# Moving wide SBUF tiles to multiples of 128 bytes in a fused attention and gated MLP kernel

**Profiler page.** One profiled execution on the slowest core, in us unless ns is written; L12 is line 12 of the kernel. 1 busy time (PEld: TensorE's weight loads), 2 busy tenths in 40 slices (PEclk: granted clock), 3 DMA queues, 4 the chain that ended last, 5 costly groups with the idle time before them and its releaser, 6 DMA issues.

```text
span 502.7 us, 7649 instructions
## 1 busy us (share of the span) xinstructions
PE 491.7 (98%) x2224; PEld 381.6 (76%) x2224; DVE 416.9 (83%) x1218; ACT 413.1 (82%) x733; POOL 145.1 (29%) x162
## 2 busy tenths in 40 slices
PE   7899999999999999999999999999999999999995
PEld 5566676776676678888888888888888888888885
DVE  6888989989977579769779798797897977977866
ACT  5977778678656798989989889899898898998974
POOL 6445265265273002001231231212312212121022
PEclk9999999999999999999999999999999999999998
DMA  6840000000000001121230211202302112022012
GB/s 171 280 118 16 1 0 2 2 1 1 2 0 1 1 2 35 34 63 38 67 106 21 83 64 61 84 22 82 104 21 83 61 56 92 21 83 63 22 42 65
DMA packets 37530, 26.02 MB, mean 52 GB/s; under 512 B 1873, under 2 KB 32642, under 8 KB 37506
## 3 DMA queue, kind: packets, MB, share of 16 engines
q1 hardware_dynamic: 37234, 25.60, 16.2%
q10 hardware_dynamic: 272, 0.13, 0.1%
HBM read 14.43 MB, written 11.27 MB: 51 GB/s over the span
## 4 chain that ended last, share of the span: by engine, by line
PE 87%; DMA 4%; DVE 4%; ACT 3%; POOL 1%; issue 1%; SPq 1%; POOLq 0%; DVEq 0%; ACTq 0%
PE ps_h L1623 45%; PE ps_yt L1410 11%; PE ps_y L1623 5%; PE ps_u L1623 5%; PE ps_g L1623 4%; PE ps_max L1367 3%; PE ps_s L1392 3%; PE ps_s L1394 3%; DMA w_raw<-w_mlp_t_dram 2%; PE ps_prep L1342 2%; PE ps_prep L1423 2%; PE ps_t L1623 1%; PE ps_prep L1337 1%; DMA x_sb<-x_dram 1%; PE ps_max L1423 1%
## 5 line engine op out<-in xcount | busy, mean ns | idle before, releaser
L1623 PE MATMUL ps_h<-h_hi,w_hi 128*128 128x512 f32 (+1 forms) x520 | 199.2, 385 | 0.0
L1623 PE MATMUL ps_h<-h_lo,w_hi 128*128 128x512 f32 (+1 forms) x520 | 198.7, 384 | 0.0
L1623 PEld LDWEIGHTS ps_h<-h_hi,w_hi 128*128 128x128 f32 x520 | 97.7, 188 | 20.3 <-ACT h_full L725 0.2
L1623 PEld LDWEIGHTS ps_h<-h_lo,w_hi 128*128 128x128 f32 x520 | 97.7, 188 | 20.1
L473 POOL TENSOR_TENSOR ln_rstd<-ln_var,minus_half 128x8 f32<-128x8 f32 (+2 forms) x20 | 28.4, 1419 | 174.1 <-DVE ln_var L294 172.5
L1076 DVE SCALAR_TENSOR_TENSOR h_full<-ps_u,scales,gate 128x512 f32<-128x512 f32 x64 | 46.4, 746 | 35.9 <-ACT gate L714 35.9
L1410 PE MATMUL ps_yt<-probs,xa 128*128 128x512 f32 (+1 forms) x192 | 74.7, 492 | 0.1
L725 ACT ACTIVATE h_full<-ps_h,scales 128x512 f32<-128x512 f32 x64 | 44.1, 688 | 23.3 <-PE ps_h L1623 11.2
L584 ACT ACTIVATE probs<-ps_s 128x512 f32<-128x512 f32 (+1 forms) x96 | 45.2, 493 | 21.7 <-PE ps_s L1394 21.1
L1087 DVE TENSOR_TENSOR h_lo<-h_full,h_hi 128x512 fp32r<-128x512 f32 x64 | 46.1, 737 | 16.8 <-ACT h_hi L730 16.7
L523 POOL TENSOR_TENSOR x_sb<-x_sb,y_ln 128x512 f32 (+1 forms) x13 | 33.7, 2593 | 79.8 <-DVE y_ln L1106 79.8
(11 more groups left out here) (164 smaller groups left out, 936.0 us busy)
## 6 DMA issues: line engine op xcount, KB each, us to landing
x_sb<-x_dram SPq DMA_DIRECT2D x7, 512.0 KB, 3.9
y_rows<-y_blocks SPq DMA_DIRECT2D x14, 256.0 KB, 2.0
y_tok<-y_rows SPq DMA_DIRECT2D x14, 256.0 KB, 2.8
out_dram<-x_sb SPq DMA_DIRECT2D x14, 256.0 KB, 2.3
x_rows<-x_blocks SPq DMA_DIRECT2D x13, 256.0 KB, 2.0
xt_raw<-x_rows SPq DMA_DIRECT2D x13, 256.0 KB, 3.1
w_raw<-w_mlp_t_dram SPq DMA_DIRECT2D x1, 2816.0 KB, 12.4
out_dram<-x_sb SPq DMA_DIRECT2D x4, 128.0 KB, 2.1
```

The lines of the kernel that those rows point to most:

```text
L1623: ins = pe.matmul(bank, w[:, chunk, cols], h[:, k, :], start=(k == 0 and n == 0), stop=(k == len(weights) - 1 and n == len(passes) - 1))
```

**Old kernel.**

| | before |
|---|---|
| time, median of 3 | 504.04 us |
| time of the profiled execution | 504.44 us |
| span of its trace | 502.7 us |
| TensorE matmul busy | 491.7 us (98%) |
| TensorE weight load busy | 381.6 us (76%) |
| VectorE busy | 416.9 us (83%) |
| ScalarE busy | 413.1 us (82%) |
| GpSimd busy | 145.1 us (29%) |
| share of the ending chain: TensorE / DMA / VectorE / ScalarE | 87% / 4% / 4% / 3% |
| mean granted TensorE clock | 0.996 |

**Reference program.**

```python
# x: (8, 1024, 128) float32; R = 64; 16 heads that share one attention matrix; hidden width 512
def attn(h):
    latent = h @ W_basis.T
    v = h @ W_v.T + b_v
    scores = latent @ latent.T / sqrt(64)        # per batch entry, causal
    y = softmax(scores) @ v
    return y @ W_o.T + b_o

def ffn(x):                                      # every weight is -1, 0 or 1, with a scale per output
    h = silu(tlin(x, w1, s1)) * tlin(x, w2, s2)
    h = gelu(tlin(h, h1, sh1))
    h = gelu(tlin(h, h2, sh2))
    return tlin(h, w3, s3)

x = x + layernorm(attn(layernorm(x)))
x = x + layernorm(ffn(layernorm(x)))
```

**Modification.** The common tiles are put in another order. The wide ones (each a multiple of 128 bytes per partition) stand first: xn2, xt_hi, xt_lo, the three xa tiles, probs and yt_sb move in front of the narrow ones. Behind them come w_x and the two o_sb (516 and 4128 bytes per partition), then the narrow tiles of 4 to 192 bytes, then an unused tile `to_line` of 64 bytes, behind which the two scopes begin. In scope `one` the narrow w_mean moves to the end. No instruction changes.

```diff
         x_sb = sb("x_sb", [P, B * NT, C])
         w_hi = sb("w_hi", [P, WK, HID], F32R)
         w_lo = sb("w_lo", [P, WK, HID], F32R)
-        scales = sb("scales", [P, 4, KC])
-        s_down_col = sb("s_down_col", [P, 1])
         ident = sb("ident", [P, P])
         mask_own = sb("mask_own", [P, BANK], BF16)
         row_max_t = sb("row_max_t", [Q, P])
+        xn2 = sb("xn2", [P, GT, C])
+        xt_hi = sb("xt_hi", [P, 1, BANK], F32R)
+        xt_lo = sb("xt_lo", [P, 1, BANK], F32R)
+        xn = [sb(f"xa{i}", [P, NT, C]) for i in range(3)]
+        probs = sb("probs", [P, probs_cols])
+        yt_sb = sb("yt_sb", [P, T])
+        w_x = sb("w_x", [P, C + 1])
+        o_sb = [sb(f"o_sb{p}", [P, NT, C + 1]) for p in range(2)]
+        scales = sb("scales", [P, 4, KC])
+        s_down_col = sb("s_down_col", [P, 1])
         ones = sb("ones", [P, 2])
         lo_max = sb("lo_max", [P, 1])
         lo_parts = sb("lo_parts", [P, B - 1])
...
         post_rstd = sb("post_rstd", [P, NT])
         post_t = sb("post_t", [P, NT])
         minus_half = sb("minus_half", [P, NT])
-        o_sb = [sb(f"o_sb{p}", [P, NT, C + 1]) for p in range(2)]
-        xn2 = sb("xn2", [P, GT, C])
-        xt_hi = sb("xt_hi", [P, 1, BANK], F32R)
-        xt_lo = sb("xt_lo", [P, 1, BANK], F32R)
-        xn = [sb(f"xa{i}", [P, NT, C]) for i in range(3)]
-        probs = sb("probs", [P, probs_cols])
-        yt_sb = sb("yt_sb", [P, T])
-        w_x = sb("w_x", [P, C + 1])
+        sb("to_line", [P, 16])
...
             b_o_pad = sb("b_o_pad", [P, P], F32, one)
-            w_mean = sb("w_mean", [P, 1], F32, one)
             neg = sb("neg", [P, P], F32R, one)
...
             row_max = sb("row_max", [P, 2, Q], F32, one)
+            w_mean = sb("w_mean", [P, 1], F32, one)
```

**Estimate beforehand.** TensorE was taken to bound the kernel, busy all of 240 to 480 us; address effects summed to 0 to 2 us saved, 0.5 us taken, giving 503.5 us, range 498.5 to 505.3 us.

**Effect.** Change in run time: +0.63%.

The kernel became 0.6% slower: 507.35 us (median of 4 runs, 506.71 to 507.78) against 504.03 us (4 runs, 504.01 to 504.34), a ratio of 1.0063 with a 95% interval of 1.0046 to 1.0081. The profiled execution took 506.71 us, its span is 505.0 us; the one before took 504.44 us with 502.7 us.

What follows compares the result with a forecast made beforehand.

Steps and rivals of the forecast that it cites:

- TensorE alone bounds the second stage, and only the pace of its matmuls can change the time.: Between 240 and 480 us TensorE is busy all 240.00 us at clock 1.00; the diff moves only addresses, no instruction.
- The time can change only if the read of the moving operand depends on where it starts (modulo 128).: Second-stage tiles began 64 bytes past a multiple of 128, xt 32, first-stage lat 96; all now begin at a multiple.
- the sum: Whole kernel: possible savings on the xt, lat and 64-past matmuls together, 0 to 2 us, of which 0.5 us was taken.
- At 64, 32 and 96 past a multiple of 128 a matmul takes 229, 234 and 235 ns, so a start at a multiple gives time back or nothing.: Old-trace matmuls of three start residues compared; the 4 to 5 ns spread might be the start's doing, or waits or other reads.
- The xt matmuls give back about 1 us.: The 16 xt matmuls of each of 16 blocks save about 1 us if the start address causes the 4 to 5 ns.
- the great unknown: Second-stage reads starting 64 bytes past a multiple of 128: about 1,100 of them, so 1 ns each is 1.1 us.
- If the new addresses are worse, 4 ns a matmul and 508.4 us.: TensorE's reads meet those of ScalarE or VectorE more often, about 4.4 us more; slower had chance 0.16.
- this lever: New addresses changing TensorE's pace by 4 ns a matmul: 508.4 us if slower, near 499 us the other way.
- ScalarE and VectorE don't care.: The subtraction takes 684 ns from either residue, and these two engines aren't the bound, so no change from them.

**Why the prediction was wrong.**

The main cause. The second stage is bound by TensorE, and most of its matmuls are those that write ps_h: they hold a chunk of the MLP weights (w_hi) still and stream the activations (h_hi, h_lo), 64 of them in each block of 512 tokens. The change moved the activations 64 bytes further from the weights, from a distance of 64 past a multiple of 256 bytes to 128 past one, and at that distance TensorE streams these matmuls more slowly: 64 of them take 14.87 to 14.93 us instead of 14.65 us. With 14.9 - 14.65 = 0.25 us in each of some 15 blocks that is 3.8 us. The 16 matmuls of a block that stream xt, the block's input, give 0.04 us back, and the 8 of ps_y, its output, take 0.02 us more. The second stage is 3.3 us longer (332.1 against 328.8 us), and the median time as well (507.35 against 504.03 us). Three runs show that the distance does it, and neither address alone. An unused tile of 64 bytes added to the old layout gave 508.83 us. The same 64 bytes in front of the weights, with the activations at the very addresses of the slow kernel, gave 503.22 us and 14.65 to 14.67 us. With both operands moved by 64 bytes it was 507.33 us and 14.87 to 14.93 us. The new order of the tiles without the 64 bytes, which keeps the old distance, took 503.83 us. The distances are worked out from the tile sizes; no trace shows an address.

Step by step:

- *TensorE alone bounds the second stage, and only the pace of its matmuls can change the time.* Right. TensorE is busy for all of the 240 us between 240 and 480 us in both kernels, at a granted clock of 1.00, with 1047 matmuls before and 1035 after. The loss is in the pace.
- *The time can change only if the read of the moving operand depends on where it starts (modulo 128).* This is the step that failed. It looked at one of two operands, and the sum (0 to 2 us saved, 0.5 us taken) held no term at all for the matmuls that stream h, of which it counted about 1,100. The ps_h matmuls among them became 3.9 ns slower each, which is 3.8 us lost. The weights were noted as staying where they were, and so dropped out of the argument; but a tile that stays takes part in the distance when the other one moves. The modulus was wrong too. With 192 bytes of filling instead of 64 every start modulo 128 is as in the slow kernel, and the time was 500.73 us.
- *At 64, 32 and 96 past a multiple of 128 a matmul takes 229, 234 and 235 ns, so a start at a multiple gives time back or nothing.* The readings were right and the conclusion was not. The first two are streams against w_hi, at a distance of 64 and of 32 past a multiple of 256; no stream against w_hi in the old trace was at 128, where the change put h. The two matmuls at 96 past, of the first stage, couldn't speak for it: their weights and moving operand both come from the lat tiles, which lie multiples of 512 bytes apart in either layout. Their pace didn't move with the start: where the next one follows without a wait, the second ps_s matmul of a pair (512 columns) is followed after 233.7 ns before and 233.4 ns after, on average, and a ps_max matmul of 512 columns lasts 482 ns before and 483 ns after. These operands are at a remainder of 0 and yet don't reach the 227 ns of ps_h at 0. They alternate with other matmuls, and why they are slower stays open. There are also 288 matmuls on lat tiles, and not the 192 that the prediction counted, 144 of them with 512 columns; as they gave nothing back, the count didn't matter.

```profile
L1369 PE MATMUL ps_max<-lat_hh 128*128 128x512 f32 x48 | 23.0, 483 | 0.1
```

- *The xt matmuls give back about 1 us.* About right in size. By their starts in the trace the 16 of a block take 3.72 us before and 3.68 us after, 0.7 us over 16 blocks. Set beside 3.8 us for the 64 of ps_h, it was the small term that had been worked out and the large one that had been left as "the great unknown".
- *If the new addresses are worse, 4 ns a matmul and 508.4 us.* The size came out, 232.8 - 228.9 = 3.9 ns for each ps_h matmul, and that is luck: the 4 ns were the step from a remainder of 64 to one of 32, and the old trace had nothing at 128. The reason given, that TensorE's reads meet those of ScalarE or VectorE, isn't borne out: with the filling in front of the weights the pace was restored, though ScalarE and VectorE kept their second-stage tiles and their work. The tiles common to both stages moved in that run too, but moving those alone, by the new order, left the 64 matmuls at 14.65 to 14.67 us. The range ended at 505.3 us although the prediction itself named this lever, which covers 72 of a block's 88 matmuls, and gave it 508.4 us. A lever of unknown sign on the bounding engine belongs inside the range.
- *ScalarE and VectorE don't care.* Right: the subtraction that forms h_lo takes 684 ns before and after.

What it is inside TensorE that makes the distance count is argued, not shown. Weights are loaded in 194 of the 240 us in which matmuls run without a gap, so two reads of the same partitions run side by side, and a clash of the two that depends on their addresses would look like this. The pace is a strict rhythm: at the old distance the starts follow each other by 226, 229 and 232 ns over and over; at the new one by 229 and 237 to 238 ns in turn, in half of the blocks, and in a longer cycle in the others; at a multiple of 256 bytes mostly by 226 to 227 ns. The rhythm proves no cause by itself, since the work of the other engines repeats from block to block as well; what speaks for the operands are the runs that moved them. The Trainium skill, "TensorE: Matmul & The Clock Gate", Step-by-step: what each phase is for, says of the two read ports that "Loading the next tile's weights doesn't steal SBUF read bandwidth from the running matmul." No row here shows the ports. But the same float32r matmuls at the same granted clock take 227 to 233 ns by the distance between the two operands, so where the weights lie does bear on the running stream, by whatever path, and the measurement decides. The same page (Back-to-back issue gap) gives the columns divided by 2.4 plus 2.5 ns as the isolated gap of one warm matmul, which makes an estimate of 216 ns for 512 columns; the ps_h matmuls of no layout tried here come nearer than 227 ns on average.

The first stage of the profile after was 1.0 us shorter. In the eight profiles the second stage starts between 172.88 and 174.02 us, and both ends have the new order of the tiles (174.02 us without the filling, 172.88 us with it). The transfer that brings the MLP weights took 12.36 us on the chain of the profile before, 11.97 us after, and 12.27 to 12.49 us in three other layouts. One profile of each can't tell this from scatter, so it isn't credited to the change.

**What to carry to other kernels.**

When a layout of SBUF changes and TensorE is the bound, list for every long stream of matmuls the distance in bytes between its stationary and its moving tile, and see what it becomes; the address of one tile by itself decided nothing here. In this kernel a distance of ps_h's operands that is a multiple of 256 bytes was the best of the four remainders tried (500.73 us against 503.2 to 508.8 us), and it cost 192 bytes of filling instead of 64. Whether 256 is the whole period isn't shown. Where no stream of the old trace has the new combination, keep the range wide enough for some ns a matmul either way, times the count.

**What the runs showed of the hardware that was not expected.**

- The pace of back-to-back float32r matmuls of 512 columns, each with its own weight load, depended on the distance between the two operands: 227 ns a matmul at a remainder of 0 by 256, 229 ns at 64, 233 ns at 96 and at 128, and 233 ns for the xt matmuls at 32. The granted clock was 1.00 in all.
- Alignment alone gave nothing: with both operands at multiples of 128 bytes the kernel took 507.35 us in one case and 500.73 us in the other, 128 bytes apart.
- A short group doesn't go by the remainder alone: the 16 xt matmuls of a block, at a remainder of 0 in six kernels, took from 3.64 us (where the stream around them was at 227 ns) to 3.70 us (where it was at 233 ns).
- The slow pace has more than one stable rhythm at the same addresses: in the kernel after blocks of 14.93 and 14.87 us follow each other.
